# Two layers of graph attention on one core: layer 0's sign tiles made for two row groups at a time

## What was changed

In layer 0 a sign instruction of ScalarE now covers the rows of this group and of the next, 1024 wide, for the chunks whose parity is that of the group; one half goes to a passing slot of toggle, the other to a store slot, where it waits for the next group. The last group's instructions, and the odd chunks of the first group, stay 512 wide. VectorE makes no signs in layer 0 any more. The toggle buffer has 8 slots in place of 4, and three groups' rows of s are kept. A load is converted in place in one ring of 12 buffers (before: 8 to land in and 8 converted), and its buffer is free when TensorE has packed it. The sums of layer 0 use PSUM banks 3 to 5 and 0 to 2 in turn, and the packed words banks 6 and 7. The loops over layer 0's groups are written out. Some buffers share memory with others.

```diff
-    NAT = 8
-    STAGES = 8
+    RING = 12
+    STORES = 6
+    PASSING = 2
+    SLOTS = PASSING + STORES
+    ROWS = 3
...
-        if L == 1:
-            return int(c % 4 != 3 and not (isinstance(g, int) and g == 0 and c < 4))
-        return int(c % 2 == 1 or (isinstance(g, int) and g >= GROUPS - 2))
...
+        return int(L == 1 and c % 4 != 3 and not (isinstance(g, int) and g == 0 and c < 4))
...
+    def made_at(g, c):
+
+        return g if g == 0 or c % 2 == g % 2 else g - 1
+
+    def signs_made(g, c):
+
+        return c + 1 if g == 0 else CHUNKS[0] + (g - 1) * (CHUNKS[0] // 2) + c // 2 + 1
+
+    MADE = (0, signs_made(GROUPS - 1, CHUNKS[0] - 1))
+
+    def pair_of(g, c):
+
+        return g * (CHUNKS[0] // 2) + c // 2
+
+    def passing_slot(g, c):
+
+        return pair_of(g, c) % PASSING
+
+    def store_slot(g, c):
+
+        return PASSING + pair_of(g, c) % STORES
+
+    def slot_of(g, c):
+
+        return passing_slot(g, c) if c % 2 == g % 2 else store_slot(g - 1, c)
+
+    def used_after(pair, later):
+
+        g, k = pair // (CHUNKS[0] // 2), pair % (CHUNKS[0] // 2)
+        return (g + later) * CHUNKS[0] + 2 * k + g % 2 + TOG + 1
+
+    def rows_landed(L, g):
+
+        return 16 * (max(g - ROWS, -1) + 2) if L == 0 else (g + (GROUPS - ROWS + 2)) * 16
 
...
+        q = 2 * r + e
         if L == 0:
-            return r, e
-        q = 2 * r + e
+            return q // 3 + (0 if side else 3), q % 3
...
-        toggle = sb("toggle", [P, TOG * BLOCK], U8)
-        stream = sb("stream", [P, STAGES + NAT, LW], BF16)
-        stage = stream[:, 0:STAGES, :]
-        natural = stream[:, STAGES:STAGES + NAT, :]
-        s_row0 = sb("s_row", [P, 2, GROUP], F32)
+        toggle = sb("toggle", [P, SLOTS * BLOCK], U8)
+        stream = sb("stream", [P, RING, LW], BF16)
+        s_row0 = sb("s_row", [P, ROWS, GROUP], F32)
         sums0 = sb("sums", [P, GT, 2 * PARTS, H], F32)
         total0 = sb("total", [P, GT, H], F32)
         x_tile0 = sb("x_tile", [P, GT, F], F32)
         y_tile0 = sb("y_tile", [P, GT, F], F32)
-        hneg0 = sb("hneg", [P, GT, F], F32)
-        th0 = sb("th", [P, GT, F], F32)
-        ex0 = sb("ex", [P, GT, F], F32)
...
+        flat0 = sums0.rearrange("p t k h -> p (t k h)")
+        th0, ex0, hneg0 = [flat0[:, k * GT * F:(k + 1) * GT * F].rearrange("p (t f) -> p t f", t=GT) for k in range(3)]
...
             def load_row(L, g):
 
-                gg = g + L * LGROUPS[0]
                 rows = GTS[L] * P
-                if not (isinstance(g, int) and g + L == 0):
-                    sp.wait_ge(row_in, gg * 16)
+                if L == 0 and g == 0:
+                    sp.dma_start(s_row0.rearrange("p s i -> p (s i)"),
+                                 s_dram[0:1, 0:ROWS * rows].to_broadcast((P, ROWS * rows))).then_inc(row_in, 16)
+                    return
+                sp.wait_ge(row_in, rows_landed(L, g) - 16)
+                settled(sp)
                 into = s_rows[L]
-                sp.dma_start(into[:, g % 2, :] if isinstance(g, int) else into[:, bass.ds(g % 2, 1), :].rearrange("p o i -> p (o i)"),
+                slot = g % (2 if L else ROWS)
+                sp.dma_start(into[:, slot, :] if isinstance(g, int) else into[:, bass.ds(slot, 1), :].rearrange("p o i -> p (o i)"),
                              s_dram[L:L + 1, bass.ds(g * rows, rows)].to_broadcast((P, rows))).then_inc(row_in, 16)
 
...
-            load_row(0, 1)
-            with sp.Fori(2, GROUPS - 2) as g:
-                sp.wait_ge(masks_ready, (g - 1) * CHUNKS[0])
-                settled(sp)
-                load_row(0, g)
-                move(0, g - 2)
-            for g in range(GROUPS - 2, GROUPS):
-                sp.wait_ge(masks_ready, (g - 1) * CHUNKS[0])
-                load_row(0, g)
+            for g in range(ROWS - 1, GROUPS):
+                if g + 1 < GROUPS:
+                    sp.wait_ge(sign_ready, signs_made(g + 1 - ROWS, CHUNKS[0] - 1))
+                    load_row(0, g + 1)
                 if g == GROUPS - 1:
-                    sp.wait_ge(conv, GROUPS * GSTEPS + STAGES)
+                    sp.wait_ge(packed, GROUPS * GSTEPS + RING)
                     when_unsafe(sp, 0, lambda: replace(0, 0, EARLY, 1))
                     load_x(1, 0, EARLY)
                 move(0, g - 2)
...
             def signs(L, g, c):
 
+                if L == 0:
+                    pair_signs(g, c)
+                    return
                 n = chunk(L, g, c)
                 act.wait_ge(chunk_used, n + 1)
-                row = (s_rows[L][:, g % 2, :] if isinstance(g, int)
-                       else s_rows[L][:, bass.ds(g % 2, 1), :].rearrange("p o i -> p (o i)"))
+                row = (s_row1[:, g % 2, :] if isinstance(g, int)
+                       else s_row1[:, bass.ds(g % 2, 1), :].rearrange("p o i -> p (o i)"))
                 settled(act)
-                for j in range(CTS[L] - own_tiles(L, g, c)):
-                    t = c * CTS[L] + j
-                    ins = nc.scalar.activation(tog[L][:, c % TOG, j, :], row, ACT.Relu,
+                for j in range(CTS[1] - own_tiles(1, g, c)):
+                    t = c * CTS[1] + j
+                    ins = nc.scalar.activation(tog[1][:, c % TOG, j, :], row, ACT.Relu,
                                                scale=STEEP, bias=steep_d[:, t:t + 1])
+                ins.then_inc(sign_ready, 1)
+
+            def pair_signs(g, c):
+
+                here, there = g % ROWS, (g + 1) % ROWS
+                step = there - here
+                if c % 2 != g % 2:
+                    first, second = store_slot(g - 1, c), None
+                else:
+                    first, second = passing_slot(g, c), store_slot(g, c)
+                    pair = pair_of(g, c)
+                    if pair >= PASSING:
+                        act.wait_ge(chunk_used, used_after(pair - PASSING, 0))
+                    if pair >= STORES - CHUNKS[0] // 2:
+                        act.wait_ge(chunk_used, used_after(pair - STORES, 1))
+                    if g == GROUPS - 1:
+                        second = None
+                for j in range(CTS[0]):
+                    t = c * CTS[0] + j
+                    if second is None:
+                        ins = nc.scalar.activation(tog[0][:, first, j, :], s_row0[:, here, :], ACT.Relu,
+                                                   scale=STEEP, bias=steep_d[:, t:t + 1])
+                    else:
+                        rows = s_row0[:, here:there + 1, :] if step == 1 else s_row0[:, ROWS - 1::-(ROWS - 1), :]
+                        ins = nc.scalar.activation(tog[0][:, first:second + 1:second - first, j, :], rows, ACT.Relu,
+                                                   scale=STEEP, bias=steep_d[:, t:t + 1])
                 ins.then_inc(sign_ready, 1)
 
             def take_sums(L, g, side):
...
+            def group0(g, limit):
+                act.wait_ge(row_in, rows_landed(0, min(g + 1, GROUPS - 1)))
+                for c in range(CHUNKS[0]):
+                    if made_at(g, c) == g and not (g == 0 and c < SPLITS // 2):
+                        signs(0, g, c)
+                    for k in words_at(c, limit):
+                        store_words(g + 1, k)
+                    if g == GROUPS - 1 and 0 < c - SQUARED <= EARLY:
+                        square_of(1, c - SQUARED - 1)
+                    if g > 0:
+                        if c == 2:
+                            take_sums(0, g - 1, (g - 1) % 2)
+                        if c == 5:
+                            tanh(0, g - 1)
+
...
-                    pool.wait_ge(conv, first_step + (s + 1))
-                    pool.dma_start(stage[:, slot, :], adj_t[bass.ds(row_tile, 1), :, s, :].rearrange("r p w -> (r p) w")
-                                 ).then_inc(stage_in[slot], 16)
+                    pool.wait_ge(packed, s + 1)
+                    pool.dma_start(stream[:, s % RING, :], adj_t[s // STEPS, :, s % STEPS, :]).then_inc(stage_in[s % RING], 16)
 
...
-            def convert(eights, s):
-
-                dve.wait_ge(stage_in[s % STAGES], (eights + (s // STAGES + 1)) * 16)
-                dve.wait_ge(packed, eights * 8 + (s + 1))
-                nc.vector.tensor_scalar(natural[:, s % NAT, :], stage[:, s % STAGES, :], 0.0, None,
+            def convert(g, s):
+
+                step = g * GSTEPS + s
+                dve.wait_ge(stage_in[step % RING], (step // RING + 1) * 16)
+                nc.vector.tensor_scalar(stream[:, step % RING, :], stream[:, step % RING, :], 0.0, None,
                                         ALU.is_gt).then_inc(conv, 1)
 
...
-                pe.wait_ge(conv, step + (STAGES + 1))
+                pe.wait_ge(conv, step + 1)
                 if s % STEPS == 0:
                     pe.wait_ge(stored, g * GT + k + 1)
-                settled(pe)
                 for j in range(LT):
                     t = (s % STEPS) * LT + j
```

(77 more changed lines are left out.)

74 lines of the change are left out of this document (29 added, 45 removed).

## The program it belongs to

```python
def _layernorm(x, axis=-1, eps=1e-5):
    m = jnp.mean(x, axis=axis, keepdims=True)
    v = jnp.var(x, axis=axis, keepdims=True)
    return (x - m) / jnp.sqrt(v + eps)
...
# one layer; N = 8192, F = 64; adj is int32 (8192, 8192), about 0.2% ones
Wh = h @ W
e = (Wh @ a1)[:, None] + (Wh @ a2)[None, :]
e = jax.nn.leaky_relu(e, negative_slope=0.2)
scores = jnp.where(adj > 0, e, NEG_INF)
attention = jax.nn.softmax(scores, axis=1)
return jax.nn.elu(attention @ Wh)
...
# twice, with the weights of layer 0 and then of layer 1
h = jnp.maximum(_layernorm(x), 0.0)
x = x + layer(h, adj)
```

## Baseline

| what | value |
|---|---|
| time, median of 3 runs | 1355.6 us (1347.88 to 1367.67) |
| span of the profiled execution | 1356.3 us |
| ScalarE busy | 1188.9 us (88%) |
| VectorE busy | 1218.6 us (90%) |
| TensorE matmul busy | 1155.1 us (85%) |
| software DMA queue | 73728 packets, 134.25 MB |
| chain that ended last | PE 37%, issue 18%, DVE 17%, DMA 10%, ACT 9% |

### Profiler output for the unedited kernel

One profiled execution on the slowest core, in us unless ns is written; L12 is line 12 of the kernel. 1 busy time (PEld: TensorE's weight loads), 2 busy tenths in 40 slices (PEclk: granted clock), 3 DMA queues, 4 the chain that ended last, 5 costly groups with the idle time before them and its releaser, 6 DMA issues.

```text
span 1356.3 us, 52679 instructions
## 1 busy us (share of the span) xinstructions
PE 1155.1 (85%) x20826; PEld 1122.8 (83%) x20826; DVE 1218.6 (90%) x2191; ACT 1188.9 (88%) x1827; POOL 317.6 (23%) x520
## 2 busy tenths in 40 slices
PE   2638988997999899999988871999899989998997
PEld 2528988986899898988988851999899989998997
DVE  6598889987899999989998959989899989998997
ACT  2285999997999999999999947999899989998995
POOL 3344444443444444444430000000000000000000
PEclk9768999997999999999999985999899989999999
DMA  9999999999999999999992010000101010100000
GB/s 168 188 197 201 205 196 209 212 211 194 178 209 212 212 211 209 212 211 211 212 204 61 6 40 17 2 26 2 34 2 34 2 34 3 33 20 16 18 2 25
DMA packets 128166, 157.29 MB, mean 116 GB/s; under 512 B 59296, under 2 KB 59424, under 8 KB 128032
## 3 DMA queue, kind: packets, MB, share of 16 engines
q0 software_dynamic: 73728, 134.25, 53.8%
q1 hardware_dynamic: 54304, 21.11, 7.0%
HBM read 285.25 MB, written 4.26 MB: 213 GB/s over the span
## 4 chain that ended last, share of the span: by engine, by line
PE 37%; issue 18%; DVE 17%; DMA 10%; ACT 9%; DVEq 1%; ACTq 0%; POOL 0%; POOLq 0%; SPq 0%
PE psum L1394 34%; DMA stream<-in_adj_dram 8%; ACT toggle L614 6%; DVE work L1048 4%; DVE work L1011 3%; DVE toggle L1043 3%; PE psum L1286 2%; DVE stream L781 2%; ACT stream L631 2%; DMA x_scratch<-y_tile 1%; DVE toggle L1025 1%; PE psum L1375 1%; DMA s_row<-s_scratch 1%; DVE work L879 0%; DVE parts_d L889 0%
## 5 line engine op out<-in xcount | busy, mean ns | idle before, releaser
L1394 PE MATMUL psum<-parts_d,toggle 128*128 128x130 f16 x8192 | 985.8, 223 | 47.3 <-DVE work L1048 43.4
L1394 PE MATMUL psum<-parts_g,work 128*128 128x130 f16 x8192 | 985.5, 222 | 0.0
L1394 PEld LDWEIGHTS psum<-parts_d,toggle 128*128 128x128 fp8e4 x8192 | 806.4, 99 | 53.1 <-issue 53.1
L1394 PEld LDWEIGHTS psum<-parts_g,work 128*128 128x128 fp8e4 x8192 | 812.6, 99 | 5.9 <-issue 1.9
L614 ACT ACTIVATE toggle<-s_row,steep_d 128x512 uint8 (+1 forms) x952 | 591.6, 731 | 0.0
L614 ACT ACTIVATE toggle<-stream,steep_d 128x1024 uint8<-128x1024 f32 x419 | 443.5, 1158 | 35.9 <-PE psum L1394 34.7
L716 POOL DMA_DIRECT2D stream<-in_adj_dram x512 | 316.3, 621 | 371.5 <-DVE stream L781 321.6
L1043 DVE TENSOR_TENSOR toggle<-work,toggle 128x1024 int32<-128x1024 int32 x256 | 312.0, 1219 | 47.1 <-ACT toggle L614 44.5
L1048 DVE TENSOR_TENSOR work<-work,toggle 128x1024 int32<-128x1024 int32 x256 | 311.6, 1217 | 0.8
L781 DVE TENSOR_SCALAR stream<-stream 128x1024 bf16<-128x1024 bf16 x512 | 205.5, 420 | 41.5 <-DMA stream<-in_adj_dram 33.9
L1011 DVE TENSOR_SCALAR work<-words 128x1024 uint16 (+1 forms) x512 | 187.5, 419 | 0.9 <-PE psum L1394 0.7
(11 more groups left out here) (140 smaller groups left out, 353.3 us busy)
## 6 DMA issues: line engine op xcount, KB each, us to landing
stream<-in_adj_dram POOLq DMA_DIRECT2D x512, 256.0 KB, 8.2
s_row<-s_scratch SPq DMA_DIRECT2D x16, 256.0 KB, 6.1
stream<-s_scratch SPq DMA_DIRECT2D x8, 512.0 KB, 4.1
toggle<-in_x_dram SPq DMA_DIRECT2D x4, 512.0 KB, 7.0
x_tile<-in_x_dram SPq DMA_DIRECT2D x16, 128.0 KB, 10.7
x_scratch<-y_tile SPq DMA_DIRECT2D x16, 128.0 KB, 9.3
stream<-x_scratch SPq DMA_DIRECT2D x4, 512.0 KB, 6.1
stream<-x_scratch SPq DMA_DIRECT2D x8, 256.0 KB, 4.3
```

Source lines behind the costliest of these rows:

```text
L1394: ins = nc.tensor.matmul(psum[:, bank, COLS[third]:COLS[third + 1]], mask.bitcast(FP8), parts[e][:, t, :, :].rearrange("p k h -> p (k h)") ...
```

## Measured

The kernel now needs 0.65% more time.

The kernel after takes 1364.96 us (median of 20 runs, 1360.54 to 1372.33) against 1359.82 us for the kernel before (20 runs, 1346.8 to 1388.58). The ratio is 1.0065, with a 95% interval of 1.0041 to 1.009: slower by 0.65%, and the interval excludes 1. The profiled execution has a span of 1361.7 us (before: 1356.3).

The account below looks back on a forecast made before the run. The prediction took the loads to set layer 0's pace, with ScalarE almost full. Gains in the middle groups, the last two and perhaps the early stretch summed to about 13 to 16 of 1355.6 us: forecast 1340 us, range 1316 to 1358.

Parts of the forecast that it names:

- 7 us in the 14 middle groups: Layer 0's 14 groups before the last two: little reaches the end while loads flow, perhaps 0.5 us won each, 7 us.
- 1 and 5 in the last two: Layer 0's last two groups, needing no loads: next to last wins about 1 us making pairs; last, bounded by VectorE, 5 us.
- plus or minus 3 in the early stretch: Early stretch of layer 0 at 181 GB/s: may gain 3 us from 12 slots or lose as much, slots freeing only after packing.
- the case for the other side: Layer 0: if 211 GB/s only mirrors ScalarE's pace, groups shrink 3 us, time about 1312 us; over 2% faster given 0.27.
- the loads are the bound: Layer 0: flat 209 GB/s, loads landing 8.3 us after issue, read as a never-empty queue; loads set the pace, ScalarE almost.
- the cost of an instruction: ScalarE signs: 0.62 us at 512 wide, 1.06 at 1024; a group's 60 narrow become 32 wide, 37.3 us becomes 33.9.
- the turn of the parity: Layer 0, where the parity turns: two passing slots can make VectorE wait for a wide pair, 2 us each second group.

## Review

### Why the prediction was wrong

I forecast 1340 us in a range of 1316 to 1358, as the likeliest case a gain of 13 to 16 us. Measured were 1365 us, 5 us slower than before by the medians (ratio 1.0065, 1.0041 to 1.009). The sum counted only the good side of one of its terms: 7 us in the 14 middle groups, 1 and 5 in the last two and plus or minus 3 in the early stretch make 10 to 16. And the case for the other side, 1312 us, lay outside the range, though a gain of over 2% had a chance of 0.27.

**The main cause.** In the middle of layer 0 the loads set the pace, so relieving ScalarE won nothing there, and signs made ahead cost time at the two ends, where I had put gains or next to nothing. With the wide signs alone undone, and all other parts of the change kept, the kernel took 1346.7 us: the wide signs cost 18 us, and the rest of the change gained 10 to 13 against the kernel before. By the profiles of these two, layer 0 is 22.5 us longer with the wide signs, 14.8 of it in the first group and 6.9 in the next to last.

**Right: the loads are the bound.** I read the flat rate of 209 GB/s as a queue that never empties. A kernel with nothing but the loads ran at the same 209 GB/s. From that I estimate a floor of 42.6 us for a group of 512 rows; the kernel before was at 43.2, and at 42.6 without one long group.

**Right: the cost of an instruction.** 0.62 and 1.06 us for 512 and 1024 columns were forecast, and 1.06 measured in layer 0. With each wide instruction made as two the kernel took 1424.7 us in one run.

**Wrong: 7 us won in 14 groups.** I gave each group 0.5 us, for ScalarE's relief, under a bound that I had just said left almost none. Groups 1 to 13 went from 43.2 to 43.4 us; with narrow signs and the rest of the change they were at 43.2. So the width bought nothing in the middle. Waits that the sum left out stand there as well: ScalarE waited 57 us in 500 for word tiles not yet packed, with wide signs behind them in its program order (18 before), and VectorE 32 us for signs (18 before). With the loads made lighter, the new order needs 42.3 us a group, the old one 41.4. But storing the word tiles a chunk later cut ScalarE's wait from 57 to 35 us and left the mean group at 43.4, so these waits by themselves are not shown to cost time while the loads bound.

**Wrong: the early stretch as plus or minus 3 us.** I looked at the load ring there and not at the signs. The first group makes its own signs and half of the next group's, and two of its four first chunks are made wide before TensorE may begin. Group 0 ended 9.5 us later (5.4 against a second profile of the kernel before), and from 104 to 119 us the loads ran at 102 GB/s. With the first group kept narrow it ended at 136.1 us and the next group took 57.5. With its slots spread better, and the word tiles stored later, it ended at 144.5. The last load landed 14.4 us later than before (7.8 against the second profile).

**Wrong: the last two groups.** I gave the next to last 1 us won. It still makes pairs, in an even group with its waits, and took 43.6 us in place of 36.9, 6.7 lost. In the last group half the signs are there already, and 2.6 us were won, where I had 5.

**Left out: the loops written out.** The diff showed it and the sum had no term for it. The kernel before with its loops written out, and nothing else, took 1.0062 of its time (1.0024 to 1.01). Its instruction traffic rose from 1.67 to 2.83 MB, over the DMA engines that the loads had full.

**The strongest case against me**, 1312 us if the rate only mirrored ScalarE's pace, was wrong too: the rate is the engines' own. My note that the turn of the parity might cost 2 us each second group had the pattern right. Even groups do take up to 48 us. But the cause that it names did not bear out: chunk 7's far half made later, to ease the turn, left the time at 1.006. Storing the word tiles a chunk later gave 1.0048, both together 1.0032, and the intervals of all three hold 1.004 to 1.0065. What makes the groups alternate isn't settled.

**How the sum closes.** By the two profiles layer 0 ends 16.5 us later: 9.5 in group 0, 2.9 in groups 1 to 13, 6.7 in group 14, less 2.6 in group 15. Layer 1, whose work is the same, is 11.6 us shorter (486.9 against 498.5 us), and 5 us remain. Against the second profile of the kernel before it is 11.8 less 8.6. I had layer 1 at no change. Why it is shorter was not found, and without it the kernel after would have been slower still.

### What to carry to other kernels

When a flat transfer rate stands beside an almost full engine, measure the transfers alone first; here that kernel would have said that a cheaper ScalarE could give at most 0.6 us a group. Work made ahead in wider instructions is paid at the start, where it stands before the first work of TensorE (the first group ended 9.5 us later), and needs slots and a place in ScalarE's program order at the moment it is issued; a saving counted only as busy time leaves these out. The fastest version kept the narrow signs and gave the memory of two sign slots to four more load slots: 0.9874 of the time before (0.9828 to 0.992), against 0.9925 with 12 load slots. Only some 2 us of that difference are the ring's by the profiles: layer 0 ended at 770.5 in place of 772.4 us, and the rest lies in layer 1, which has no loads. It pays to look where in the time a gain stands before it is put down to a change.

### What the hardware showed that I had not expected

- Written-out loops made the kernel slower by 0.6%, in a kernel whose loads keep the DMA engines full. From 104 to 704 us the kernel before fetched 0.26 MB of instructions by its queue 8, the one with written-out loops 1.41 MB. The Trainium skill, "Runtime: NRT & Kernel Launch", section Instruction fetch mechanics, says that a taken branch out of the present window forces a new fetch, and names this as one reason why kernels prefer full unrolling. Here the loops fetched less and ran faster. That the traffic is why was not tested by itself.
- Layer 1, with unchanged work, took 495.5 and 498.5 us in two profiles of the kernel before, 497.5 with its loads made lighter and 496.8 with its loops written out; 486.9 to 492.5 in the kernel after and its seven variants with wide signs, 493.2 with each wide sign made as two; and 486.8, 494.1, 495.0, 496.2 and 497.0 in five kernels with narrow signs. In the kernel before an even group (2, 4, 6) starts with TensorE idle for 4.7 to 5.4 us before the sums of the one before are taken, and its first chunk then takes 5.7 to 7.2 us; in the kernel after TensorE is idle for under 3 us and the chunk takes 4.5 us. The waits for that, from 930 to 1290 us, first of the kernel before, then of the kernel after:

```profile
PE psum L1375 <- ACT stream L631: 11.5, 5, 4.7
...
PE psum L1375 <- issue: 5.4, 1, 5.4
```

```profile
PE psum L1413 <- ACT stream L670: 9.4, 5, 2.9
```

The granted clock from 1090 to 1150 us was 0.94 in the kernel before and 1.00 in the kernel after. The length of the idle time does not settle it alone: in the kernel with narrow signs and 12 load slots the first chunk of group 4 took 7.2 us after 3.0 us idle. What sets the rhythm stays open.
